# Selective scan with a quantised feed-forward: z copies of the first chunk moved behind the first decays, chunk pieces placed anew

## The diff under test

In the first chunk the copies of z pieces 1 to 4 move to positions 0, 2 and 3 of the scans, behind the decays there; du of pair 0 comes ahead of the closing multiply of the last but one weight group (8); the last group (9) has its scales made on VectorE ahead of `x_low` and its closing multiply at position 3; every weight group has a semaphore of its own for its save. In all chunks the pieces stand at other positions, and four pieces use another bank. The tables are cut here to the entries around the start of a chunk and some in the middle; GpSimd multiplies by C in the same number of units as before.

```diff
+FIRST_Z = {0: (1,), 2: (2,), 3: (3, 4)}
+LATE_Z = (1, 2, 3, 4)
...
-    ("c", 6): 0, ("c", 7): 1 ... ("h", 1): 1, ("h", 3): 0 ... ("o", 2): 1
+    ("c", 6): 1, ("c", 7): 0 ... ("h", 1): 0, ("h", 3): 1 ... ("o", 2): 0
...
 PE_STEPS = {
-    1: [("d", 3, 0)], 2: [("z", 5, 0), ("y", 6, -1), ("y", 7, -1)], 5: [("o", (0, 0), -1), ("z", 6, 0)],
+    2: [("z", 5, 0), ("y", 6, -1), ("y", 7, -1)], 3: [("z", 6, 0), ("o", (0, 0), -1)],
...
-    53: [("d", 0, 1)], 54: [("d", 1, 1)], 55: [("z", 1, 1)], 58: [("z", 2, 1)], 59: [("z", 3, 1)], 61: [("z", 4, 1)],
-    62: [("d", 2, 1)],
+    50: [("y", 4, 0)], 51: [("y", 5, 0), ("z", 0, 1)], 52: [("x", 0, 1)], 53: [("d", 0, 1), ("d", 1, 1)],
+    54: [("z", 1, 1)], 60: [("z", 2, 1), ("z", 3, 1)], 62: [("z", 4, 1), ("d", 2, 1)], 63: [("d", 3, 1)],
...
 ACT_STEPS = {
-    0: [("z_out", 4, 0), ("ln_sum", 1, 1)], 1: [("xd", 1, 0)], 2: [("y_out", 6, -1)], 3: [("softplus", 1, 0)],
-    4: [("y_out", 7, -1)], 5: [("z_out", 5, 0), ("ln_sum", 2, 1), ("ln_sum", 3, 1), ("ln_square", 0, 1)],
+    2: [("z_out", 4, 0)], 3: [("softplus", 1, 0), ("y_out", 7, -1)], 4: [("y_out", 6, -1)],
+    5: [("z_out", 5, 0), ("ln_sum", 2, 1), ("ln_sum", 3, 1), ("ln_square", 0, 1)], 6: [("ln_square", 1, 1)],
...
-    56: [("x_out", 0, 1)], 57: [("softplus", 0, 1)], 58: [("xd", 0, 1)], 61: [("z_out", 1, 1), ("ln_sum", 0, 2)],
-    62: [("z_out", 2, 1), ("lead", 0, 1)], 63: [("z_out", 3, 1)],
+    55: [("z_out", 0, 1)], 56: [("x_out", 0, 1)], 57: [("softplus", 0, 1)], 59: [("lead", 0, 1)],
+    60: [("xd", 1, 1), ("ln_sum", 0, 2), ("z_out", 1, 1)], 61: [("z_out", 2, 1)], 62: [("ln_sum", 1, 2)],
+    63: [("xd", 0, 1), ("z_out", 3, 1)],
...
 POOL_STEPS = {
-    0: [("lead_mul", 0, 0)], 5: [("du", 1, 0)], 9: [("newton", 0, 1)], 11: [("lead_mul", 1, 0)], 23: [("du", 2, 0)],
-    30: [("lead_mul", 2, 0)], 44: [("du", 3, 0)], 47: [("lead_mul", 3, 0)], 59: [("du", 0, 1)],
+    6: [("du", 1, 0)], 7: [("lead_mul", 1, 0)], 13: [("newton", 0, 1)], 21: [("du", 2, 0)], 31: [("lead_mul", 2, 0)],
+    45: [("du", 3, 0)], 47: [("lead_mul", 3, 0)], 58: [("du", 0, 1)], 59: [("lead_mul", 0, 1)],
...
-                        prep_close(LAST - 1)                      # end of prepare() on GpSimd
...
-                        if c.reg is None and c.off == 0 and u in (0, SLOTS - 2):
-                            pool.wait_ge(prep_saved[PREP_RING], late_saves(LAST - 1 if u + 2 < SLOTS else LAST))
+                        if c.reg is None and c.off == 0 and u in range(0, SLOTS, 2):
+                            g = PREP_RING + u // 2
+                            pool.wait_ge(prep_saved[g], 16 * len(PREP[g]))
...
                                 HAVE[step](arg, cc)
+                                if cc.reg is None and cc.off == 0 and (step, arg) == ("du", 0):
+                                    prep_close(LAST - 1)
...
-                            if c.reg is None and c.off == 0 and pos == 1:
+                            if c.reg is None and c.off == 0 and pos == 3:
                                 prep_close(LAST)
...
-                            for step, arg, cc in steps(ACT_STEPS, c, pos):
+                            first = c.reg is None and c.off == 0
+                            late = [("z_out", j, c) for j in FIRST_Z.get(pos, ())] if first else []
+                            for step, arg, cc in late + steps(ACT_STEPS, c, pos):
+                                if (step, cc.reg, cc.off) == ("z_out", None, 0) and arg in LATE_Z and (step, arg, cc) not in late:
+                                    continue
                                 HAVE[step](arg, cc)
...
-                                    elif (step, arg) == ("xd", 1):
+                                    elif (step, arg) == ("z_out", 2):
                                         row_out(3)
...
+                        prep_of(LAST)                             # end of prepare() on VectorE
...
                         if step == "x_low":
-                            prep_of(LAST)
                             prep_round(LAST - 1)
                             prep_round(LAST)
...
-                                    elif (step, arg) == ("d", 0):
+                                    elif (step, arg) == ("d", 1):
                                         row_mm(2)
-                                    elif (step, arg) == ("d", 1):
+                                    elif (step, arg) == ("z", 1):
                                         row_mm(3)
```

More of the change, by code:

```diff
@@ L41 @@
 PE_STEPS = {
[12 rows of a table removed]
[11 rows of a table added]
 }
 ACT_STEPS = {
-    0: [("z_out", 4, 0), ("ln_sum", 1, 1)], 1: [("xd", 1, 0)], 2: [("y_out", 6, -1)], 3: [("softplus", 1, 0)],
-    4: [("y_out", 7, -1)], 5: [("z_out", 5, 0), ("ln_sum", 2, 1), ("ln_sum", 3, 1), ("ln_square", 0, 1)],
-    6: [("ln_square", 1, 1)], 7: [("ln_square", 2, 1), ("ln_square", 3, 1)], 8: [("z_out", 6, 0), ("seed", 0, 1)],
-    9: [("lead", 1, 0), ("xd", 2, 0)], 10: [("residual", 0, -1)], 12: [("xd", 3, 0)],
-    14: [("ln_apply", 0, 1), ("z_out", 7, 0)], 15: [("residual", 1, -1)], 16: [("softplus", 2, 0)],
@@ L61 @@
-    19: [("y_out", 1, 0), ("y_out", 0, 0), ("ln_apply", 1, 1)], 20: [("residual", 2, -1)], 21: [("silu_z", 0, 0)],
-    22: [("ln_apply", 2, 1), ("ln_apply", 3, 1)], 23: [("h_out", 2, 1)], 24: [("residual", 3, -1)],
-    25: [("h_out", 0, 1), ("h_out", 3, 1), ("lead", 2, 0)], 26: [("h_out", 1, 1)], 27: [("in_out", 0, 1)],
-    28: [("in_out", 1, 1)], 30: [("xd", 5, 0)], 31: [("conv_out", 0, 1)], 32: [("in_out", 2, 1)],
-    34: [("conv_out", 1, 1), ("y_out", 3, 0), ("y_out", 2, 0), ("xd", 4, 0)], 36: [("in_out", 3, 1)],
@@ L71 @@
-    62: [("z_out", 2, 1), ("lead", 0, 1)], 63: [("z_out", 3, 1)],
+    2: [("z_out", 4, 0)], 3: [("softplus", 1, 0), ("y_out", 7, -1)], 4: [("y_out", 6, -1)],
+    5: [("z_out", 5, 0), ("ln_sum", 2, 1), ("ln_sum", 3, 1), ("ln_square", 0, 1)], 6: [("ln_square", 1, 1)],
+    7: [("ln_square", 2, 1), ("lead", 1, 0), ("ln_square", 3, 1)],
+    10: [("z_out", 6, 0), ("seed", 0, 1), ("residual", 0, -1)], 11: [("xd", 2, 0)], 14: [("residual", 1, -1)],
+    15: [("z_out", 7, 0), ("xd", 3, 0)], 16: [("softplus", 2, 0)], 18: [("ln_apply", 0, 1)],
@@ new lines @@
+    19: [("y_out", 1, 0), ("ln_apply", 1, 1)], 20: [("y_out", 0, 0), ("residual", 2, -1)], 21: [("silu_z", 0, 0)],
+    22: [("ln_apply", 2, 1), ("ln_apply", 3, 1)], 23: [("h_out", 2, 1)], 24: [("residual", 3, -1)],
+    25: [("lead", 2, 0), ("h_out", 3, 1), ("h_out", 1, 1)], 26: [("h_out", 0, 1)], 27: [("in_out", 0, 1)],
+    29: [("in_out", 1, 1)], 30: [("conv_out", 0, 1)], 31: [("xd", 4, 0)], 32: [("in_out", 2, 1)],
+    33: [("xd", 5, 0), ("conv_out", 1, 1)], 34: [("y_out", 3, 0)], 35: [("y_out", 2, 0)],
@@ new lines @@
+    36: [("in_out", 3, 1), ("conv_out", 2, 1)], 38: [("in_out", 4, 1)], 39: [("softplus", 3, 0)],
+    41: [("conv_out", 3, 1)], 43: [("conv_out", 4, 1), ("xd", 7, 0), ("in_out", 5, 1)],
+    45: [("conv_out", 5, 1), ("in_out", 6, 1)], 46: [("lead", 3, 0)], 47: [("conv_out", 6, 1)], 49: [("in_out", 7, 1)],
+    50: [("conv_out", 7, 1), ("xd", 6, 0)], 51: [("y_out", 4, 0), ("y_out", 5, 0)], 53: [("silu_x", 0, 1)],
+    55: [("z_out", 0, 1)], 56: [("x_out", 0, 1)], 57: [("softplus", 0, 1)], 59: [("lead", 0, 1)],
@@ L74 @@
     (4, 0): [("gate", 6, -1)], (4, 1): [("gate", 7, -1)], (21, 0): [("gate", 0, 0)], (33, 0): [("gate", 1, 0)],
-    (37, 0): [("gate", 2, 0)], (50, 0): [("gate", 3, 0)], (51, 1): [("gate", 4, 0)], (52, 1): [("gate", 5, 0)],
+    (37, 0): [("gate", 2, 0)], (47, 1): [("gate", 3, 0)], (51, 1): [("gate", 4, 0)], (52, 0): [("gate", 5, 0)],
     (55, 1): [("x_low", 0, 1)],
@@ L83 @@
 SP_STEPS = {
[L84 to L90, removed]
+    2: [("load_win", 13, 0)], 3: [("load_win", 14, 0)], 7: [("load_win", 0, 1)],
+    8: [("load_xr", 1, -1), ("load_win", 15, 0)], 9: [("load_win", 1, 1)], 16: [("load_xr", 3, -1)],
+    22: [("load_win", 2, 1)], 29: [("load_win", 3, 1), ("save_x1", 1, -1)], 32: [("load_win", 4, 1)],
+    33: [("save_x1", 0, -1)], 35: [("save_x1", 2, -1)], 36: [("load_win", 5, 1)], 39: [("load_win", 6, 1)],
+    47: [("load_win", 7, 1)], 48: [("load_xr", 2, 0)], 49: [("load_win", 8, 1), ("load_xr", 0, 0)],
+    51: [("save_x1", 3, -1)], 53: [("load_win", 9, 1)], 54: [("load_win", 10, 1)], 56: [("load_win", 11, 1)],
+    57: [("load_x", 0, 2)], 59: [("save_bc", 0, 1)], 61: [("load_win", 12, 1)],
 }
@@ L93 @@
     0, 2, 3, 4, 6, 7, 9, 10, 11, 13, 15, 16, 18, 20, 21, 22, 24, 25, 27, 28, 30, 31, 33, 34, 36, 38, 39, 41, 42, 43, 44,
-    45, 47, 49, 50, 52, 53, 55, 56, 57, 59, 60, 61, 63,
+    45, 47, 49, 50, 52, 53, 55, 56, 57, 58, 60, 61, 63,
 )
@@ L229, in adaln_block @@
         prep_loaded = [sem(f"prep_loaded{i}") for i in range(PREP_RING)]
-        prep_saved = [sem(f"prep_saved{i}") for i in range(PREP_RING + 1)]
+        prep_saved = [sem(f"prep_saved{i}") for i in range(len(PREP))]
         EARLY_ROWS = 4
@@ L314, in prep_save @@
```

(4 more changed lines are left out.)

## The program it belongs to

```python
h = _layernorm(x) * (1 + ca) + sa            # x: 8192 x 512
xc, z = split(h @ W_in.T)                    # 1024 channels each
xc = silu(conv4(xc))                         # depthwise, 4 taps
dlt, Bm, Cm = split(xc @ W_xproj.T)          # 32, 16, 16
delta = softplus(dlt @ W_dt.T + b_dt)
A = -exp(A_log)                              # 1024 x 16
# for every token: h = exp(delta*A) * h + delta*B*xc ; y = sum_n h*C
y = (y + xc * D) * silu(z)
x = x + ga * (y @ W_out.T)
h = _layernorm(x) * (1 + cb) + sb
# every matrix in fp4 steps by blocks of 16, tokens too
x = x + gb * fp4_linear(silu(fp4_linear(h, w_gate)) * fp4_linear(h, w_up), w_down)
```

## The kernel as it stood

| what | value |
|---|---|
| median of 3 runs | 5216.49 us |
| profiled execution, its own time | 5215.41 us |
| its span | 5213.5 us |
| granted TensorE clock, mean | 0.979 |
| busy over the span: PE, DVE, ACT, POOL | 91%, 91%, 66%, 73% |
| busy of 1000 us, from 1000 to 2000 us: PE, DVE, ACT, POOL | 898.5, 950.8, 803.8, 959.2 us |
| busy of 50 us, from 50 to 100 us: PE, DVE, ACT, POOL | 46.9, 48.2, 9.8, 43.8 us |
| busy of 50 us, from 100 to 150 us: PE, DVE, ACT, POOL | 33.5, 29.8, 21.8, 32.4 us |

### Profiler output for the unedited kernel

How to read it: one execution, slowest core, us unless ns; L and a number is a source line. 1 busy time by engine, 2 the same in 40 slices (tenths; PEclk the granted TensorE clock), 3 DMA queues, 4 the chain that set the end, 5 groups by cost and what they waited for, 6 DMA issues and landing times. The chain is left out here.

```text
span 5213.5 us, 65887 instructions
## 1 busy us (share of the span) xinstructions
PE 4746.8 (91%) x21964; PEld 3282.5 (63%) x21964; DVE 4731.3 (91%) x3781; ACT 3466.9 (66%) x7501; POOL 3807.4 (73%) x1770
## 2 busy tenths in 40 slices
PE   8789899898988988989889898877999999999999
PEld 3455555555555555555555555555888888888888
DVE  7899999999999999999999999997888888888887
ACT  3787878778787787877877778765444444444442
POOL 5999999999999999999999999994322222222231
PEclk9899999999999999999999999988999999999999
DMA  7555555555655556555565665654001001001000
GB/s 252 173 188 191 190 198 184 195 191 187 201 183 193 195 186 201 182 192 196 187 203 184 192 193 182 192 174 156 25 33 35 31 31 37 31 31 37 31 31 29
DMA packets 402664, 745.70 MB, mean 143 GB/s; under 512 B 44083, under 2 KB 44211, under 8 KB 402198
## 3 DMA queue, kind: packets, MB, share of 16 engines
q1 hardware_dynamic: 401590, 738.08, 42.9%
q0 software_dynamic: 736, 3.41, 0.2%
HBM read 698.05 MB, written 43.26 MB: 142 GB/s over the span
## 5 line engine op out<-in xcount | busy, mean ns | idle before, releaser
L725 POOL TENSOR_TENSOR slot<-du,b_row 128x1024 f32<-128x1024 f32 x1024 | 2395.7, 2367 | 2.2 <-DMA down_quantised<-slot 1.2
L1070 DVE TENSOR_TENSOR_SCAN decays<-decays,state,slot 128x1024 f32<-128x1024 f32 x704 | 1650.2, 2344 | 43.8 <-ACT slot L944 42.7
L935 ACT ACTIVATE decays<-delta,rate 128x512 f32<-128x512 f32 x2048 | 1328.5, 681 | 24.4 <-issue 0.2
L1203 PEld LDWEIGHTS y_ps<-ident,slot 128*128 128x128 f32 x8192 | 957.6, 144 | 307.0 <-issue 246.2
L1126 PE MATMUL work_ps<-h_t,win 128*128 128x512 f32 x2048 | 958.5, 612 | 158.1 <-ACT delta L859 109.1
L1203 PE MATMUL y_ps<-ident,slot 128*128 128x128 f32 x8192 | 1039.0, 277 | 38.6 <-POOL slot L732 26.9
L1076 DVE TENSOR_TENSOR slot<-decays,c_row 128x1024 f32<-128x1024 f32 x704 | 861.7, 1224 | 68.6 <-DVE decays L1070 2.3
L1588 POOL TENSOR_TENSOR hq<-hid,qinv 128x1408 f32<-128x1408 f32 x63 | 163.4, 2593 | 1018.5 <-DVE qinv L1614 1018.5
L732 POOL TENSOR_TENSOR slot<-slot,c_row 128x1024 f32<-128x1024 f32 x320 | 755.1, 2360 | 147.6 <-ACT state L921 145.6
L1070 DVE TENSOR_TENSOR_SCAN slot<-decays,state,slot 128x1024 f32<-128x1024 f32 x320 | 749.9, 2343 | 47.1 <-ACT slot L944 47.1
L1126 PEld LDWEIGHTS work_ps<-h_t,win 128*128 128x128 f32 x2048 | 382.0, 195 | 586.2 <-issue 468.0
(11 more groups left out here) (279 smaller groups left out, 7576.4 us busy)
## 6 DMA issues: line engine op xcount, KB each, us to landing
b_row<-b_c_rows SPq DMA_DIRECT2D x1024, 256.0 KB, 3.9
c_row<-b_c_rows SPq DMA_DIRECT2D x1024, 256.0 KB, 3.7
win<-in_w_in SPq DMA_DIRECT2D x256, 256.0 KB, 4.3
xt<-in_x SPq DMA_DIRECT2D x16, 1024.0 KB, 7.1
xr<-in_x SPq DMA_DIRECT2D x64, 256.0 KB, 4.3
x_after_mamba<-xr SPq DMA_DIRECT2D x64, 256.0 KB, 4.2
xa<-x_after_mamba SPq DMA_DIRECT2D x64, 256.0 KB, 3.0
xres<-x_after_mamba SPq DMA_DIRECT2D x64, 256.0 KB, 2.6
```

The source lines that it names most:

```text
L725: pool.tensor_tensor(slot[:, u % SLOTS, :, :], du[:, p % 2, :, :], two(b_row[:, u % BC_RING, :]), ALU.mult).then_inc(S["ub_ready"], 1)
L935: act.activation(decay[u % 2][:, i, :], delta[:, p % 2, i, :], ACT.Exp, scale=rate[:, 2 * p + i, n:n + 1]).then_inc(S["decay_ready"], 1)
L1070: dve.tensor_tensor_scan(d if u in DVE_C else h, d, h, state[:, 2 * p, n:n + 1], ALU.mult, ALU.add).then_inc(S["scan_done"], 1)
L1203: op = pe.matmul(y_ps[i][:, s, :], slot[:, u % SLOTS, i, s * P:(s + 1) * P], ident[:, :], is_transpose=True, start=False, stop=(n == N - 1 ...
```

## Forecast, written ahead of the run

The prediction took ScalarE's waits to hold the first scan and VectorE and GpSimd to limit the loop. It summed 5216.5 - 11 (start, after what is given back) - 5 (loop) = 5200 us, range 5180 to 5217.

## Timing with the edit

The edit hardly moved the run time (-0.24%).

The changed kernel takes 5202.34 us (median of 10 runs, 5199.49 to 5210.45), the kernel before on the same chip 5216.1 us (10 runs, 5211.38 to 5220.55). The ratio is 0.9976, with a 95% interval of 0.9968 to 0.9985: 13.8 us less. The profiled executions are closer together: 5215.41 us before, 5204.81 us after, with spans of 5213.5 and 5202.6 us.

A forecast was written before the change was run, and what follows sets the result against it.

The forecast's parts named there:

- The start of the scans: First chunk: z copies, third row product and last weight groups stop delaying the scans; first scan near 122.7 us, 14.6 us earlier.
- What is given back: Fourth unit: ScalarE waits for z 3, z 4, two dt pieces and a softplus; scans stand for perhaps 4 us.
- The loop: All chunks: new places of ScalarE's pieces shift waits by a microsecond a chunk either way; 5 us of gain over the kernel.
- the sum of 16 us: Whole kernel: 11 us from the start of the scans and 5 us from the loop, taken off 5216.5 us.

The follow-up runs named there:

- code alone: The changed code of the first chunk with the tables and banks of the kernel before; 5203.35 us, ratio to before 0.9979.

## Review

### Why the prediction was right, and which step of it was wrong

**Main cause.** The gain is made at the start of the scans: the z copies on ScalarE, two row products on TensorE and the last weight groups on VectorE and GpSimd no longer hold up the first units, and GpSimd's ninth product with B (that of the ninth unit) comes 10.1 us earlier. The new places have no part in what the scans gain. With the changed code of the first chunk and the old tables the kernel took 5203.35 us (ratio to before 0.9979, 0.9969 to 0.9988) against 5202.34 us for the whole change (0.9976, 0.9968 to 0.9985), with the last of 1,024 scans 10.1 us earlier than before, 8.9 us in the whole change. With the new tables alone the last scan stood at 3573.63 us, where the kernel before has it at 3573.62 us; the time, 5212.55 us, has a ratio of 0.9993 (0.9983 to 1.0002), which leaves room for a few microseconds outside the scans.

**The start of the scans: right.** The forecast was a last rounding at 120.2 us, a first scan at 122.7 us, and 14.6 us gained there. Measured: 121.2, 123.49 and 13.8 us; rounding starts behind the last part of the dt projection on VectorE, which came 0.9 us later than before (110.55 in place of 109.61 us). The reason held as well: ScalarE waited in its own program's order for products of TensorE whose copies nobody needed yet. With the z copies put back ahead of the decays the first scan stood at 133.12 us, and 5207.14 us were measured. The Trainium skill (page "PSUM — Partial Sum Buffer", section "Engine vs sequencer instructions") states that the queues of ScalarE, VectorE and GpSimd are strictly first in, first out. The trace of the kernel before agrees, with 8.74 us of ScalarE idle up to 128.33 us ahead of a copy, and another 4.6 us ahead of two more, when the decays behind them had their delta since 117.0 us and their rounding since 123.5 us.

**Three edits, not three gains.** Put back into the changed kernel one at a time, the z copies delayed GpSimd's ninth product with B by 6.5 us, the row products of TensorE by 6.6, and the order of the last weight groups by 12.1 us. That is 25.2 us, where all three together had gained 10.1. They lie on chains that meet at the first decays and the first product with B (z pieces on ScalarE, rounding on VectorE, du and closing multiply on GpSimd, delta from TensorE), and whichever is late holds both. The prediction took the latest of the chains and not their sum, which is why it came out.

**What is given back: right in size, wrong in cause.** The forecast said that z piece 4, dt piece 3 and the second softplus would stop ScalarE at the fourth unit and cost about 4 us. The stop is there, 5.88 us ahead of the fifth scan, and the lead of the scans over the kernel before falls from 13.8 to 9.8 us. But with that softplus and the copies moved one to two units later, the fifth scan came 4.3 us earlier, the sixteenth no earlier at all, the second chunk 1.6 us later, and every chunk from the third on 0.7 to 0.8 us earlier. The lead at the first scan was larger than the real gain to begin with: in the kernel before, GpSimd had already closed the last weight group (2.59 us and its 0.6 us of issue) ahead of the third product, and in the changed kernel it does so at 132.38 us, behind the first scans. VectorE's scans had run ahead of GpSimd's work, and giving that lead up cost next to nothing. Counted on GpSimd, the gain is 10.1 us at the ninth product with B (162.9 to 152.8 us): 5.1 us by an earlier first product, 5.0 us by less idle time behind it.

**The loop: wrong.** This is the step that failed: 5 us were expected of the new places in the tables, from shorter waits in the loop. Over twelve chunks one takes 215.0 us before and 215.1 us in the changed kernel. GpSimd waited 10.7 us less for saved states in four chunks and 11.2 us more for sums, leads and delta. That fewer waits of one group mean a shorter chunk is a wrong reading where the other waits of the same engine grow. The changed kernel even lost 2.2 us once, in its second chunk, as the last section shows.

**The end: not foreseen, and it hid the miss.** The scans gained 8.9 us in the profiled executions and the whole span 10.9; the timed runs say 13.8. Between the last scan and the feed-forward's first quantising product on GpSimd there are these times. (The feed-forward's first matmuls stand near 3,616 us, not from about 3,700 us on.)

| kernel | us | TensorE busy | granted clock |
|---|---|---|---|
| before; code alone | 77.5 | 58.9 | 0.81 |
| changed | 75.6 | 56.6 | 0.85 |
| new tables alone | 72.7 | 53.3 | 0.92 |

With the row products put back, and with the second softplus later, it is 75.6 us as well; with the z copies back, and with the weight groups back, 72.7. The work there is the same in all: the other engines are busy for the same time within 0.3 us in the four kernels of the table (VectorE 42.4, ScalarE 43.7, GpSimd 14.9 us before). What differs is TensorE's granted clock. So the sum of 16 us that was forecast came near 13.8 us by 10 to 11 us of the start, as said, and by time outside the scans in place of the 5 us in the loop. That the two came out alike is luck.

How much the end gives in the timed runs stays open, since each kernel has one profile: the code alone has the end of the kernel before in its profile, and its median is still 14.0 us under that of before. The timed runs do show that the time of one and the same kernel goes with its mean granted clock: the code alone took 5200.6 to 5203.8 us in its six runs at 0.980 or 0.981, and 5205.4 to 5207.3 us in its four at 0.979. The changed kernel's profiled run is one of its slower ones, 2.5 us over its median.

### What to carry to other kernels

Where several engines hand over from one stage to the next, write down when each chain is ready for the first piece of the new stage: in this kernel each of the three orders, put back alone, took 6.5 us or more of the 10 away at GpSimd's ninth product with B, so any two of them gave 3.6 us or less there. One alone was not measured. Count a gain on the engine that carries most of the next stage's work, here GpSimd (start, plus work, plus idle), and not by the first visible event: the first scan came 13.8 us earlier, and 10 us were real. A table of places that removes one group of waits has to be judged by the length of a chunk, which here was 215.0 us before and 215.1 us after.

### What the runs showed of the hardware that was not expected

**TensorE's clock decides 2 to 5 us at the change of stage.** The same ten microseconds, 40 us after the last scan, in the kernel before and in the kernel with the new tables alone, whose last scans are 0.01 us apart (stretch; us; busy and count of PE, PEld, DVE, ACT, POOL; granted clock; DMA share, GB/s):

```profile
3613.62:3623.62 10.00, 7.99 (x29) 6.33 (x28) 2.73 (x5) 2.38 (x5) 0.55 (x1) 0.66 0.88 342
```

```profile
3613.62:3623.62 10.00, 8.12 (x43) 6.84 (x44) 4.34 (x7) 3.14 (x7) 0.00 (x0) 1.00 0.81 326
```

Before, the granted clock is 0.66 of full speed over this stretch, a mean of the two levels of 1.2 and 2.4 GHz, and 29 matmuls run in it; with the new tables it is 1.00, and 43 run. The first products of the feed-forward then look like this, before:

```profile
3616.66 0.63 PE L1740 MATMUL gate_ps<-w_gate_lo,hx_hi 128*128 128x512 f32 x1
3617.09 0.63 PE L1741 MATMUL gate_ps<-w_gate_hi,hx_lo 128*128 128x512 f32 x1
```

and with the new tables:

```profile
3615.84 0.40 PE L1740 MATMUL gate_ps<-w_gate_lo,hx_hi 128*128 128x512 f32 x1
3616.07 0.40 PE L1741 MATMUL gate_ps<-w_gate_hi,hx_lo 128*128 128x512 f32 x1
```

Start to start they are 0.43 and 0.23 us apart. TensorE had nearly the same idle times ahead in both, the longest of them 3.50 and 3.49 us. The Trainium skill (page "TensorE: Matmul & The Clock Gate", section "What's actually happening") says that the activity is judged over windows that run free of the kernel, so that one and the same kernel has more or fewer slow matmuls from run to run. By that the end of this kernel could take some microseconds more or less with no change of its code. The traces agree in that kernels with the same end differ by 4.7 us there; that one kernel's end does so from run to run is not shown, as each has one profile.

**The same in a chunk.** The 2.2 us that the changed kernel lost in its second chunk begin with the eight passes of one convolution piece, which run in part at the lower clock (granted 0.68 over them), where the kernel with the z copies back has them at the full one (start, us, instruction):

```profile
473.91 5.37 PE L1140 MATMUL work_ps<-raw,diag 128*128 128x512 f32 x8 [1.83 <-ACT delta L860]
...
496.74 2.36 POOL L724 TENSOR_TENSOR slot<-du,b_row 128x1024 f32<-128x1024 f32 x1 [2.10 <-PE y_ps L1208]
```

```profile
481.36 3.67 PE L1140 MATMUL work_ps<-raw,diag 128*128 128x512 f32 x8 [1.81 <-ACT delta L860]
...
502.49 2.36 POOL L724 TENSOR_TENSOR slot<-du,b_row 128x1024 f32<-128x1024 f32 x1 [0.41 <-PE y_ps L1208]
```

5.37 us in place of 3.67, 1.7 us more; TensorE works without a pause from there on, and 23 us later GpSimd waits 2.10 us in place of 0.41, 1.7 us more, for a sum that TensorE makes late. With the row products back, the third chunk and not the second took 217.4 us, with the clock at 0.89 in the same part of the chunk. So TensorE, at 91% busy over 1000 us in the loop, is no bound on average and still costs 2 us where its clock falls ahead of a dense stretch.

Elsewhere in the loop a slightly lower clock shows no loss: from 1000 to 2000 us the granted clock is 0.99 before and 0.98 in the changed kernel, TensorE is busy for 898.5 and 910.6 us, and a chunk takes the same time.
